# Turned maxima of both parities in one transposition, a clamp on ScalarE, small scales and a scan in other waits, and attention sums by channel halves

**Profile.** How to read it: one execution, slowest core, us unless ns; L and a number is a source line. 1 busy time by engine, 2 the same in 40 slices (tenths; PEclk the granted TensorE clock), 3 DMA queues, 4 the chain that set the end, 5 groups by cost and what they waited for, 6 DMA issues and landing times.

```text
span 75.8 us, 1856 instructions; the slowest of 8 cores (75.3 to 75.8 us)
## 1 busy us (share of the span) xinstructions
PE 64.5 (85%) x715; PEld 45.1 (60%) x715; DVE 63.5 (84%) x156; ACT 47.2 (62%) x101; POOL 24.1 (32%) x36
## 2 busy tenths in 40 slices
PE   4996878998899997998999998999799999878030
PEld 1325534885478685566778574445796888767010
DVE  0089999899999999996796997997898989866880
ACT  3267379039998627898499957754662079569200
POOL 7330000700599960009910000560000951390000
PEclk9999999999999999999999999999999999999965
DMA  0948999999896100000296968881000000000002
GB/s 3 205 23 274 366 276 353 335 303 349 260 325 197 25 4 9 0 0 9 36 129 98 164 116 176 162 205 29 0 0 0 0 9 0 0 0 0 4 0 69
DMA packets 4586, 8.55 MB, mean 113 GB/s; under 512 B 834, under 2 KB 3682, under 8 KB 4322
## 3 DMA queue, kind: packets, MB, share of 16 engines
q1 hardware_dynamic: 4000, 8.23, 41.8%
q10 hardware_dynamic: 578, 0.21, 1.5%
HBM read 8.29 MB, written 0.16 MB: 112 GB/s over the span
## 4 chain that ended last, share of the span: by engine, by line
PE 46%; DVE 27%; ACT 13%; issue 5%; DMA 4%; DVEq 1%
PE bank L593 7%; PE bank L584 5%; DMA lead<-in_lead 4%; PE bank L853 4%; ACT L404 3%; PE bank L631 3%; DVE fwd_even L989 3%; PE bank L882 3%; PE bank L864 3%; PE bank L706 3%; PE bank L662 2%; DVE fwd_odd L989 2%; PE bank L847 2%; DVE bwd_even L987 2%; ACT q_heads L453 2%
## 5 line engine op out<-in xcount | busy, mean ns | idle before, releaser
L404 ACT ACT_TABLE_LOAD x6 | 7.7, 1283 | 1.3 <-PEq L1396 1.2
L460 ACT ACTIVATE probs<-bank 128x1024 f32<-128x1024 f32 x6 | 5.8, 1023 | 2.5 <-PE bank L593 2.3
L601 PE MATMUL bank<-still 128*128 128x512 bf16 x15 | 5.1, 505 | 1.1 <-POOL still L328 1.1
L584 PE MATMUL bank<-consts_bf 128*128 128x256 bf16 (+1 forms) x24 | 5.2, 311 | 0.9 <-ACT k_heads L453 0.5
L987 DVE TENSOR_TENSOR_SCAN bwd_odd<-seq,numbers 128x255 f32<-128x255 f32 (+1 forms) x8 | 5.9, 755 | 0.0
L989 DVE TENSOR_TENSOR_SCAN fwd_even<-numbers,seq 128x256 f32<-128x256 f32 x8 | 5.8, 737 | 0.0
L1259 DVE TENSOR_TENSOR probs<-bank,wmask 128x1024 f32<-128x1024 f32 x4 | 4.8, 1221 | 0.6 <-PE bank L882 0.6
L987 DVE TENSOR_TENSOR_SCAN bwd_even<-seq,numbers 128x255 f32<-128x255 f32 x8 | 5.2, 668 | 0.0
L989 DVE TENSOR_TENSOR_SCAN fwd_odd<-numbers,seq 128x256 f32<-128x256 f32 (+1 forms) x8 | 5.1, 673 | 0.0
L1070 DVE TENSOR_REDUCE row_max<-bank 128x4 f32<-128x1024 f32 x4 | 4.8, 1220 | 0.0
L371 POOL TENSOR_TENSOR eu<-fwd_even,rec 128x512 f32<-128x512 f32 x1 | 1.3, 1272 | 10.1 <-DVE b2s L1193 10.1
(11 more groups left out here) (246 smaller groups left out, 181.2 us busy)
## 6 DMA issues: line engine op xcount, KB each, us to landing
switch<-in_switch SPq DMA_DIRECT2D x1, 2048.0 KB, 14.0
wmask<-decay_rows SPq DMA_DIRECT2D x1, 2048.0 KB, 16.7
weights<-in_weights SPq DMA_DIRECT2D x1, 1280.0 KB, 17.5
weights<-in_weights SPq DMA_DIRECT2D x1, 768.0 KB, 5.6
weights<-in_weights SPq DMA_DIRECT2D x1, 512.0 KB, 8.1
consts<-in_consts SPq DMA_DIRECT2D x1, 469.5 KB, 6.7
fk<-in_fside SPq DMA_DIRECT2D x1, 256.0 KB, 3.1
x<-in_x SPq DMA_DIRECT2D x1, 256.0 KB, 3.8
```

The source lines that it names most:

```text
L404: A.add_instruction(mybir.InstLoadActFuncSet(name=nc.get_next_instruction_name(), act_func_set_id=which))
L460: A.activation(probs[:, 2 * u + rp], pair(base + 2 * rp)[:].rearrange("p (b n) -> p b n", b=2), ACT.Exp, scale=D0 ** -0.5).then_inc(s["pro ...
L584: mm(four(base + g, n)[:, :, masked_at[kind]], identb, (later if masked_at is LATER else later_turned).unsqueeze(1).to_broadcast([P, 512 / ...
L601: mm(bk(at), still[:, 0:P], still[:], start=True, stop=True)
```

**Old kernel.**

| what | value |
|---|---|
| median of 3 runs | 77.55 us (77.45 to 77.55) |
| profiled execution: its own time | 77.55 us |
| profiled execution: span on the slowest core | 75.8 us (the eight cores 75.3 to 75.8) |
| granted TensorE clock, mean of each core | 0.973 to 0.994 |
| TensorE matmul busy | 64.5 us (85%) |
| VectorE busy | 63.5 us (84%) |
| ScalarE busy | 47.2 us (62%) |
| GpSimd busy | 24.1 us (32%) |

**Computes.**

```python
def cond(r, k, v, w, u, time_emb):               # four times
    ek = exp(minimum(k, 30)); ekv = ek * v
    nf, df = scan(ekv, ek)                        # forward:  a = a * decay + x
    nb, db = scan_reversed(ekv, ek)
    euk = exp(minimum(u + k, 30))
    num = nf + nb - ekv + euk * v
    den = df + db - ek + euk
    return sigmoid(r) * (num / maximum(den, 1e-8)) * (0.8 + 0.2 * tf)

def attention(x, Wq, Wk, Wv, Wo):                 # layer 0
    att = q @ k.T / sqrt(16) + causal_mask
    return softmax(att, axis=-1) @ v @ Wo.T
...
# layer 0 goes on with top-2 experts and a product with w3, layer 1 with an RWKV mixer and an FP8 product
```

**Modification.** The row maxima of even and odd heads are written interleaved into one tile of 128 columns, transposed together, and split by a mask of parity when they are added to the queries. Layer 1's denominator is clamped on ScalarE (Relu of the value less 1e-8, then plus 1e-8), and its reciprocal is spread among the copies of the values. Product `eu[:, 2, 0]` comes earlier on GpSimd. On VectorE the small scales move ahead of the second addition of the maxima, `scan(2, 1, False, 0)` behind it, and `scan(3, 0, False, 0)` from before the copies of `zaug` to where the scales were. The late keys are exponentiated by channel half, the sums follow in that order, and each half is turned as soon as its two copies are there. The four PSUM tensors of two banks become two of four banks.

```diff
@@ -70,7 +70,7 @@
 NSMALL = LESS_COL + 2
 
 CONSTS = {"ident": P, "mean8": P, "centre": P, "ones": P, "negd": P, "negi": P, "smask": P, "diagm": 32,
-          "bdm": 8, "place": P, "iota": 1, "negj": 1, "eps": 1}
+          "bdm": 8, "place": P, "iota": 1, "negj": 1, "eps": 1, "least": 1, "drop": 1}
 CONST_AT = dict(zip(CONSTS, np.cumsum([0] + list(CONSTS.values())).tolist()))
 NCONST = sum(CONSTS.values())
 MATS = ["q0", "k0", "v0", "o0", "w3", "r1", "k1", "v1", "g1", "o1"]
@@ -84,7 +84,6 @@
 LATER_TURNED = {"wide": slice(0, P), "narrow": slice(0, P)}
 TURN_BANK = [4, 0]
 V_BANK = [5, 6]
-MAX_AT = 16
 
 
 VAR_BANK = [4, 5]
@@ -94,7 +93,7 @@
 
 SCANS_DONE = {(1, 1): 1, (1, 0): 2, (3, 1): 3, (3, 0): 4}
 
-GROUPS = [(0, 0), (1, 0), (0, 1), (1, 1)]
+GROUPS = [(0, 0), (0, 1), (1, 0), (1, 1)]
 
 
 def build(nc, d):
@@ -146,7 +145,7 @@
         qe = sb("q_heads", [P, 2, NB, T])
         ke = sb("k_heads", [P, 2, NB, T])
         vaug = sb("vaug", [P, TB, H0, 2 * D0])
-        mx = sb("row_max", [P, TB, NB, 272])
+        mx = sb("row_max", [P, TB, NB, P])
         probs = sb("probs", [P, 6, 2, 512])
         zaug = sb("zaug", [P, len(GROUPS), T])
         rden = sb("rden", [P, NB, TB * 8])
@@ -238,13 +237,13 @@
         gam2, keep_r = number("gam2", NB), number("keep_r", NB)
 
         masked = probs[:, 0:4]
-        bank = [ctx.enter_context(nc.psum_tensor(f"bank{i}", [P, 1024], F32)) for i in range(0, 8, 2)]
+        bank = [ctx.enter_context(nc.psum_tensor(f"bank{i}", [P, 2048], F32)) for i in range(0, 8, 4)]
 
         def bk(i):
-            return bank[i // 2][:, 512 * (i % 2):512 * (i % 2) + 512]
+            return bank[i // 4][:, 512 * (i % 4):512 * (i % 4) + 512]
 
         def pair(i):
-            return bank[i // 2]
+            return bank[i // 4][:, 512 * (i % 4):512 * (i % 4) + 1024]
 
         def mat(name):
             return wall[:, MATS.index(name), :].rearrange("p (k o) -> p k o", k=NB)
@@ -260,12 +259,12 @@
             return bk(base).rearrange("p (b t) -> p b t", t=unit)
 
         def wide_max(kb, rp):
-            places = mx[:, 1, kb, MAX_AT:MAX_AT + 256].rearrange("p (e g c) -> p g e c", e=2, g=RG)
-            return places[:, 2 * rp:2 * rp + 2, :, 0]
+            places = mx[:, 1, kb].rearrange("p (g e c) -> p g e c", g=RG, e=2)
+            return places[:, 2 * rp:2 * rp + 2, ::-1, 0]
 
         def narrow_max(rp):
-            places = mx[:, 0, :, MAX_AT:MAX_AT + 256].rearrange("p k (e g c) -> p g k e c", e=2, g=RG)
-            return places[:, 2 * rp:2 * rp + 2, :, :, 0]
+            places = mx[:, 0].rearrange("p k (g e c) -> p g k e c", g=RG, e=2)
+            return places[:, 2 * rp:2 * rp + 2, :, ::-1, 0]
 
         def outer(ap, n):
             return ap.unsqueeze(1).to_broadcast([ap.shape[0], n, ap.shape[1]])
@@ -347,13 +346,14 @@
             f, b = fwds[1], bwds[1]
             link(G.tensor_tensor(f[:, 1], f[:, 1], b[:, 1], ALU.add))
             pool.wait_ge(s["euk"], 2)
-            link(G.tensor_tensor(f[:, 1], f[:, 1], eu[:, 1, 1], ALU.add))
-            G.tensor_scalar(f[:, 1], f[:, 1], 1e-8, None, ALU.max).then_inc(s["den_max1"], 1)
+            G.tensor_tensor(f[:, 1], f[:, 1], eu[:, 1, 1], ALU.add).then_inc(s["den_sum1"], 1)
             G.tensor_tensor(eu[:, 1, 0], eu[:, 1, 1], fk[:], ALU.mult).then_inc(s["eukv"], 1)
             pool.wait_ge(s["scan_done"], SCANS_DONE[1, 0])
             link(G.tensor_tensor(f[:, 0], f[:, 0], b[:, 0], ALU.add))
             pool.wait_ge(s["eukv"], 1)
             G.tensor_tensor(eu[:, 1, 0], eu[:, 1, 0], f[:, 0], ALU.add).then_inc(s["num_sum1"], 1)
+            pool.wait_ge(s["euk"], 3)
+            G.tensor_tensor(eu[:, 2, 0], eu[:, 2, 1], fk[:], ALU.mult).then_inc(s["eukv"], 1)
             pool.wait_ge(s["num_sum1"], 1)
             G.memset(bwd_odd[:, :, :, OWN - 1:OWN], 0.0).then_inc(s["own_padded"], 1)
             pool.wait_ge(s["st_full"], len(ST_UNITS))
@@ -363,8 +363,6 @@
             pool.wait_ge(s["den_max1"], 1)
             G.tensor_tensor(eu[:, 1, 0], eu[:, 1, 0], rec[:, 1], ALU.mult)
             G.tensor_tensor(eu[:, 1, 1], f[:, 1], rec[:, 1], ALU.mult).then_inc(s["rec_used"], 1)
-            pool.wait_ge(s["euk"], 3)
-            G.tensor_tensor(eu[:, 2, 0], eu[:, 2, 1], fk[:], ALU.mult).then_inc(s["eukv"], 1)
             pool.wait_ge(s["b2s"], 1)
             pool.wait_ge(s["rec"], 2)
             pool.wait_ge(s["eukv"], 2)
@@ -457,7 +455,7 @@
                 kind, kb, base = ST_UNITS[u]
                 act.wait_ge(s["st_full"], u + 1)
                 for rp in range(2):
-                    A.activation(probs[:, 2 * u + rp], pair(base + 2 * rp)[:].rearrange("p (b n) -> p b n", b=2),
+                    A.activation(probs[:, 2 * u + rp], pair(base + 2 * rp).rearrange("p (b n) -> p b n", b=2),
                                  ACT.Exp, scale=D0 ** -0.5).then_inc(s["probs"], 1)
 
             heads("q", qe, 0, 4, False)
@@ -481,14 +479,22 @@
                 A.activation(vaug[:, t, :, 0:D0], bk(V_BANK[t])[:, 0:C].rearrange("p (h c) -> p h c", h=H0),
                              ACT.Copy).then_inc(s["vaug"], 1)
 
+            act.wait_ge(s["den_sum1"], 1)
+            link(A.activation(fwds[1][:, 1], fwds[1][:, 1], ACT.Relu, bias=const("drop")))
+            A.activation(fwds[1][:, 1], fwds[1][:, 1], ACT.Identity, bias=const("least")).then_inc(s["den_max1"], 1)
             act.wait_ge(s["vaug_ones"], 1)
+            values(0)
             act.wait_ge(s["den_max1"], 1)
-            reciprocal(rec[:, 1], fwds[1][:, 1])
-            values(0)
+            link(A.activation(rec[:, 1], fwds[1][:, 1], ACT.Ln))
             values(1)
+            A.activation(rec[:, 1], rec[:, 1], ACT.Exp, scale=-1.0).then_inc(s["rec"], 1)
             exponentials(0)
             exponentials(1)
-            exponentials(2)
+            act.wait_ge(s["st_full"], len(ST_UNITS))
+            for kb in range(NB):
+                A.activation(probs[:, 4 + kb].rearrange("p r (b n) -> p (r b) n", b=2),
+                             bank[1][:].rearrange("p (g n) -> p g n", g=RG)[:, :, T * kb:T * kb + T],
+                             ACT.Exp, scale=D0 ** -0.5).then_inc(s["probs"], 1)
             for n in (0, 2):
                 act.wait_ge(s["av_full"], n + 1)
                 A.activation(zaug[:, n], bk(n)[:, 0:T], ACT.Copy).then_inc(s["zaug"], 1)
@@ -521,7 +527,7 @@
             for k in range(TOPK):
                 act.wait_ge(s["h_full"], k + 1)
                 A.activation(gel[:, k].rearrange("p (b t) -> p b t", b=NB),
-                             pair((4, 0)[k])[:].rearrange("p (b t) -> p b t", b=NB)[:, :, 0:T], ACT.Gelu,
+                             pair((4, 0)[k]).rearrange("p (b t) -> p b t", b=NB)[:, :, 0:T], ACT.Gelu,
                              bias=ew[:, k, DH:DH + 1]).then_inc(s["gel"], 1)
             load(SIGMOID_SET)
             for k in range(NB):
@@ -641,10 +647,8 @@
 
             def turned_max(kb):
                 pe.wait_ge(s["max_done"], (4, 6)[kb])
-                for e in range(2):
-                    for t in range(TB):
-                        last = nc.tensor.transpose(bk(TURN_BANK[kb])[:, e * T + t * P:e * T + (t + 1) * P],
-                                                   mx[:, t, kb, 144 * e:144 * e + P], ident)
+                for t in range(TB):
+                    last = nc.tensor.transpose(bk(TURN_BANK[kb])[:, t * P:(t + 1) * P], mx[:, t, kb], ident)
                 last.then_inc(s["mt_full"], 1)
 
             def column_scores(u, order, ready):
@@ -667,13 +671,14 @@
                 for j in range(GH):
                     rr, e = divmod(j, 2)
                     last = mm(bk(n)[32 * j:32 * j + 32, P:T], vaug[:, 1, 8 * kb + 4 * rp + j],
-                              probs[:, 4 + rp, rr, P * (2 * kb + e):P * (2 * kb + e) + P], start=False, stop=True,
+                              probs[:, 4 + kb, rp, T * rr + P * e:T * rr + P * e + P], start=False, stop=True,
                               tile_position=(0, 32 * j))
                 last.then_inc(s["av_full"], 1)
 
             def turn(kb):
 
-                pe.wait_ge(s[("zaug", "zaug_odd")[kb]], 2)
+                pe.wait_ge(s["zaug"], kb + 1)
+                pe.wait_ge(s["zaug_odd"], kb + 1)
                 for t in range(TB):
                     for rp in range(2):
                         last = nc.tensor.transpose(bk(4 + kb)[:, (2 * t + rp) * P:(2 * t + rp + 1) * P],
@@ -735,18 +740,23 @@
             column_scores(1, (3, 2, 1, 0), turned_in_odd)
             column_scores(2, range(RG), lambda g: pe.wait_ge(s["probs"], g // 2 + 1))
 
-            for n in range(len(GROUPS)):
-                pe.wait_ge(s["probs"], 3 + n // 2)
-                weighted_wide(n)
-            for rp in range(2):
-                pe.wait_ge(s["probs"], 5 + rp)
-                for kb in range(NB):
-                    weighted_narrow(GROUPS.index((kb, rp)))
+            pe.wait_ge(s["probs"], 3)
+            weighted_wide(0)
+            weighted_wide(1)
```

(44 more changed lines are left out.)

**Estimate beforehand.** The prediction took the chain of waits through TensorE, ScalarE and VectorE in layer 0's attention as the bound. Gains of 0.2 + 0.45 + 0.05 = 0.7 us from 77.55 gave 76.85 us, range 76.45 to 77.35 us.

**Outcome.** Run time went up by 3.8%.

| | before | after |
|---|---|---|
| median of 4 runs | 77.55 us (77.45 to 77.62) | 81.39 us (80.11 to 82.33) |
| ratio to before | | 1.0377, 95% interval 1.0298 to 1.0457 |
| profiled execution: time, span of the slowest core | 77.55, 75.8 us | 80.11, 78.3 us |
| spans of the eight cores in it | 75.3 to 75.8 us | 74.6 to 78.3 us |

The ratio leaves out runs that look disturbed, among them those more than 1.5% above the fastest of their kernel, which in a kernel as uneven as this one are its own slow ones (here 81.96 and 82.33 us), so here and in the experiments it can be lower than the quotient of the medians. The kernel became slower by 3.8 us in the median, and it became uneven. These are all cores of the profiled execution after the change: span and mean granted TensorE clock.

What follows compares the result with a forecast made beforehand.

Steps and rivals of the forecast that it cites:

- second turned maximum: Layer 0's attention: two transposes 0.30 us instead of 0.60, addition 0.82 instead of 0.70; gain about 0.2 us.
- should end in time: Before the second maximum's addition: the scales, now ahead of it in place of a scan, were claimed not to delay it.
- The terms of the sum: Layer 0's attention and later: 0.2 + 0.45 + 0.05 = 0.7 us gained from 77.55 us.
- The end of attention: Layer 0: by channel halves, the first half's transpositions follow the last sums at once instead of at 35.65; another 0.45 us.
- hold z1 up: Before z1: forward scans end about 0.5 us later, products near 37.4, z1 can start near 39.9; just hidden.
- The exchange of the small scales for a scan behind the router sums: Later in the kernel: a scan takes the place of the scales, with nearly no difference, 0.05 us.
- The rival named in the forecast: Small dependent scales delay the second maximum by 0.3 us, making GpSimd's products and z1 late: 77.9 us; chance of slower 0.08.

**Why the forecast was wrong.**

The forecast was 76.85 us (76.45 to 77.35) with a chance of 0.85 of a faster kernel; 81.39 us was measured.

- **The main cause of the slower time is a late fetch of TensorE's program.** The program reaches TensorE in DMA packets of 16 KB. In the changed kernel the third of them starts at 42 to 49 us on six of eight cores, where it started at 35.4 to 36.0 us on all of them before. Where it starts at 47 us or later, TensorE runs out of instructions in the middle of the second expert product. Over eleven profiled executions with 88 cores, 17 cores had the packet at 47.0 us or later and all 17 had a pause there, of 0.21 to 2.41 us and always after the 956th of TensorE's instructions in the trace; the other 71, with the packet at 45.6 us or earlier, had none. With TensorE's program made 24 instructions longer at its start and nothing else changed, the third packet came by 35.7 us on every core and the kernel took 78.58 us instead of 81.39 us (1.0110 of the time before, instead of 1.0377). What is left above 77.55 us fits a sixth packet that the longer program brings: on the three cores where it met the stores of the output, the first store took 2.6 to 3.2 instead of 1.6 us, and they spanned 76.4 to 76.8 us, the others 75.1 to 75.7 us. A pause can cost more than its length, since the granted clock fell to 0.50 with the two of 2.41 us, the one of 2.13 us and one of the four of 1.86 us; such cores spanned 79.0 to 81.2 us.
- **A second cost is the wait for the input scale.** The forecast put the small scales ahead of the second turned maximum and said that they "should end in time". They are only instructions of 0.15 to 0.21 us, but the first needs an input that lands behind the weights, 25.6 to 28.7 us into the run on the eight cores. On the slowest core of the profiled execution VectorE waited 1.29 us, TensorE's granted clock then fell to 0.50, and the last scores ended 2.7 us late, so that this core's 78.3 us come mostly from the wait and the others' 76.0 to 77.0 us from the late packet. This step failed, and the trace of before could have told it: the scale was issued at 9.4 us and took 16.8 us there, so it landed at 26.2 us, with the scales now to start near 27.2 us, and on two other cores it landed at 28.2 and 28.4 us. With the scale sent early the kernel took 79.56 us, a ratio of 1.0172. How much of the loss is this wait in the median stays open. With the fetch on time, sending the scale early changed nothing (78.72 against 78.58 us). In the run with the old issue the waits were 1.00, 1.00 and 0.61 us, the clock stayed at 1.00, and two cores with only such a wait spanned 75.7 and 75.6 us, about 0.4 us more than those without.
- **The terms of the sum gave about 0.5 us, not 0.7, on cores that neither trouble touched.** The four such cores of the profiled execution spanned 0.3 to 0.7 us less than before, 0.5 us in the mean; that core 0 shows the forecast 0.7 us (74.6 against 75.3 us) is luck, because 0.10 us of it was there already when the second maximum was turned, a start that came between 0.15 us earlier and 0.28 us later than before on these four cores. The second turned maximum was mis-sized: forecast 0.2 us, it gave 0.03 us. Two transposes took 0.38 us instead of four in 0.60, not 0.30, and two additions took 0.89 us instead of one in 0.70, not 0.82. The end of attention, forecast at 0.45 us, gave 0.36 us by the start of z1. Its transpositions do follow the last sums with no wait, but the sums in their new order took 2.74 us and not 2.56 (core 0). VectorE and GpSimd didn't hold z1 up, as forecast, with 0.87 us to spare before z1. The exchange of the small scales for a scan behind the router sums gave 0.11 us, not 0.05: on core 0 the logits are added at 43.70 instead of 44.30 us, where z1 was 0.49 us earlier.
- **The rival named in the forecast** was a delay of the second maximum by the chain of small scales, 77.9 us. The place was right on one core; the mechanism was the input, not the chain, and the size left out the clock: the scores ended 2.7 us late, where the rival reckoned with a delay of 0.3 us.
- **The step that failed** is therefore twofold: the claim that the scales end in time, where their input held VectorE for 1.29 us on one core, and a term that the sum put at nothing without a reason, the supply of TensorE's instructions, where it stood still for up to 1.58 us in the profiled execution. The sum counted instructions and semaphores among engines, and took for granted that instructions and inputs are there. It was also read from one core, and the metric is the slowest of eight: a delay that strikes some cores in each execution is paid nearly always. Without both troubles the kernel would probably have become a little faster. Cores of all the changed kernels that had neither pause nor wait nor slow stores spanned 74.6 to 75.4 us; with the 1.8 us between the slowest span and the time this gives about 77.2 us at most, an estimate, since no run had only such cores.
- **Open:** what makes the third fetch late. The lateness arises between TensorE's arrival at its 700th instruction, at 35.0 to 35.5 us on seven of the eight cores of the changed kernel and at 38.1 us on the one that had waited, and the start of the packet, 0.6 to 12.5 us later. It isn't the decay mask's load that starts it: with the load issued about 1.3 us or 4.5 us later the kernel took 81.80 (81.13 with the scale early) and 82.48 us with late fetches still there, one of them at 39.0 us, before the load was issued on that core (40.1 us). Whether the load holds a late fetch longer was not isolated. In the kernel before, issued about 0.6 us earlier, it cost nothing (77.73 us). With the four removed matmuls made up at the start and the scale early, the fetch was late on three of eight cores (79.42 us), with the scale early alone it was late on six (79.56 us), and with 24 instructions more on none. So it seems to hang on where TensorE's program is cut against the work and its waits, but the rule wasn't found.

**What to carry to other kernels.**

Before moving an instruction ahead on an engine, look up when each of its inputs lands, on every core, and not only how long the instruction takes; send a tiny input with the first ones. The Trainium skill has a rule near to this in "DMA: Bandwidth & Descriptors", section "Rules for kernel authors": issue the DMA early and wait on its semaphore late. Here the wait moved about 17 us forward, to 27 us, while the issue stayed where it was; 0.2 KB took 17.7 us behind the weights, and 3.1 to 3.9 us when sent ahead of them from another queue. When a change alters the number or the order of matmuls in a long unrolled program, look at gaps marked "issue" (no semaphore ended them) in the middle of a run of equal matmuls and at the instruction packets of all cores, since one late block can cost more than the change brings.

**What the runs showed of the hardware.**

- A gap of TensorE's instruction supply looks like this: the same instruction on every core, no releaser, and a packet of 16 KB on the instruction queue that starts 2.2 to 2.7 us before TensorE goes on. With four matmuls more at the start of the program the gap stood four matmuls earlier in the work, after the eighth instead of the twelfth of 32.
- On all 88 profiled cores the third instruction packet started at TensorE's 698th instruction in the trace or later, and the 17 pauses all stood after the 956th, about one packet of 256 instructions further on. On these 17 cores the packet started 11.2 to 13.4 us after TensorE reached its 700th instruction, on the 71 others 10.3 us after it at the latest.
- A program that is longer by 24 instructions had one packet more, on 14 of 16 cores. Where that packet started at 73 us, two stores of 64 KB took 3.0 and 3.1 us instead of 1.6; over eight such cores in two runs the first store took 2.4 to 3.2 us, against 1.6 to 1.7 us on the other eight.
- Lack of work for TensorE lowered its clock in two places. After a stretch with 0.43 of 2 us busy, which held a wait of 1.29 us for an input, the granted share was 0.50, while behind four waits of 0.61 to 1.00 us at the same place it stayed at 1.00. It fell to 0.50 with the instruction gaps of 2.41, 2.41 and 2.13 us and with one of 1.86 us, and stayed at 1.00 with three others of 1.86 us. The Trainium skill's "TensorE: Matmul & The Clock Gate", section "What's actually happening", has the array's clock at 1.2 or 2.4 GHz, depending on how busy it has been; the share of 0.50 agrees.
